# First contexts in three key parts, sums of a strip ahead of the next maximum, and last stores waited for one stage later

**Trace summary.** The page is one execution under the profiler, slowest core; times in us unless marked ns, Lnnn a source line. Parts: engine busy times, 40 slices in busy tenths (PEclk is TensorE's granted clock), DMA queues, the critical chain, the costliest instruction groups (busy, mean ns, idle before and its releaser), DMA issues. The chain is left out here.

```text
span 2291.5 us, 54453 instructions
## 1 busy us (share of the span) xinstructions
PE 2096.8 (92%) x22906; PEld 1260.3 (55%) x22906; DVE 1497.6 (65%) x2543; ACT 1110.7 (48%) x2351; POOL 53.5 (2%) x109
## 2 busy tenths in 40 slices
PE   6999999999998699999997798999679999999987
PEld 4667667676676133333334566776425555555553
DVE  4543543544434799999971666666568888888846
ACT  3433433433333288888883122222117777777731
POOL 0000000000000000000000000000000000000000
PEclk9999999999999699999998999999869999999987
DMA  7665655456452434445312113110143344434210
GB/s 264 230 146 162 203 165 169 163 168 209 135 155 109 94 82 102 129 96 152 92 45 82 31 25 73 22 21 14 20 74 74 70 97 84 80 89 91 52 39 32
DMA packets 149813, 237.00 MB, mean 103 GB/s; under 512 B 77482, under 2 KB 91618, under 8 KB 149570
## 3 DMA queue, kind: packets, MB, share of 16 engines
q1 hardware_dynamic: 149570, 233.53, 37.8%
HBM read 151.50 MB, written 79.07 MB: 101 GB/s over the span
## 5 line engine op out<-in xcount | busy, mean ns | idle before, releaser
L1671 DVE TENSOR_REDUCE xa_mxp<-xa_mps 128x1 f32<-128x500 f32 (+1 forms) x1024 | 799.0, 834 | 107.8 <-PE xa_mps L1525 96.4
L1647 ACT ACTIVATE xa_p<-xa_sps 128x448 f32<-128x448 f32 (+1 forms) x1536 | 731.2, 546 | 243.3 <-PE xa_sps L1580 229.7
L1566 PE MATMUL xa_ops<-xa_p,xa_v 128*32 128x224 f32 (+1 forms) x4608 | 314.7, 361 | 3.8 <-issue 0.4
L215 PE MATMUL kv_vps<-kv_whi,kv_chi 128*128 128x256 f16 (+1 forms) x768 | 211.7, 276 | 0.6 <-ACT kv_vout L251 0.2
L215 PE MATMUL kv_vps<-kv_wlo,kv_chi 128*128 128x256 f16 (+1 forms) x768 | 211.6, 275 | 0.0
L215 PE MATMUL kv_vps<-kv_whi,kv_clo 128*128 128x256 f16 (+1 forms) x768 | 211.4, 275 | 0.0
L289 DVE SCALAR_TENSOR_TENSOR kv_klo<-kv_kps,kv_khi 128x500 f16<-128x500 f32 x96 | 65.1, 678 | 218.8 <-ACT kv_khi L242 218.8
L1525 PE MATMUL xa_mps<-fw_kst,fw_qst 104*32 104x500 f16 (+3 forms) x960 | 156.4, 410 | 35.1 <-PEq L43 27.2
L1580 PE MATMUL xa_sps<-fw_qst,fw_kst 50*128 50x224 f16 (+3 forms) x1536 | 178.9, 264 | 3.2 <-ACT xa_p L1647 3.0
L1580 PE MATMUL xa_sps<-xa_qst,xa_kst 50*128 50x224 f16 (+3 forms) x1536 | 175.7, 261 | 5.3 <-ACT xa_p L1647 3.2
L242 ACT ACTIVATE kv_khi<-kv_kps 128x500 f16<-128x500 f32 x96 | 56.4, 587 | 250.1 <-PE kv_kps L205 249.0
(11 more groups left out here) (172 smaller groups left out, 2660.9 us busy)
## 6 DMA issues: line engine op xcount, KB each, us to landing
kv_ctx<-in_ctxT SPq DMA_DIRECT2D x64, 750.0 KB, 8.8
scr_v<-kv_vout SPq DMA_DIRECT2D x32, 824.0 KB, 6.2
scr_k<-kv_khi SPq DMA_DIRECT2D x64, 375.0 KB
xa_v<-scr_v SPq DMA_DIRECT2D x24, 824.0 KB, 5.0
scr_k<-kv_klo SPq DMA_DIRECT2D x32, 375.0 KB
fw_kst<-scr_k SPq DMA_DIRECT2D x32, 281.2 KB, 4.7
xa_kst<-scr_k SPq DMA_DIRECT2D x32, 281.2 KB, 4.7
fw_kst<-scr_k SPq DMA_DIRECT2D x16, 562.5 KB, 6.0
```

Of the source, the lines that this page charges most:

```text
L215: mm = pe.matmul(self.vps[m % self.NB][0:rows, 0:256], c[:, k, m * CH:m * CH + rows], w[:, k, 256:512], start=(t == 0 and k == 0), stop=(t ...
L1566: mm = pe.matmul(ops[32 * c:32 * c + 32, 0:QG], v[u][0:n, (k * G + 4 * h + c) * VS:(k * G + 4 * h + c) * VS + 32], p[0:n, unit % PR, s * Q ...
L1647: nc.scalar.activation(p[0:rows, n % PR, :], sps[n % SR][0:rows, 0:QP], ACT.Exp).then_inc(p_sb, 1)
L1671: return nc.vector.tensor_reduce(dst, src, AX.X, ALU.max)
```

**Starting point.**

| What | us |
|---|---|
| time, median of 3 runs | 2292.29 |
| the profiled execution's own time | 2293.41 |
| its span | 2291.5 |
| TensorE (PE) busy in the span | 2096.8 (92%) |
| VectorE (DVE) busy | 1497.6 (65%) |
| ScalarE (ACT) busy | 1110.7 (48%) |
| PE waits in 42 to 720 us for the scaled strip (L573 for L703) | 25.8 in 13 waits, longest 2.3 |
| PE waits in 42 to 720 us for a low half (L205 for L265) | 4.1 in 8 waits |
| a low half of 1500 columns, VectorE (L265) | 1.72 |
| mask, maximum, subtraction of a strip, VectorE (L691, L694, L695) | 0.68, 0.69, 0.69 |
| sum, reciprocal, scaling of a strip, VectorE (L700, L701, L703) | 0.68, 0.20, 0.69 |
| exponential of a strip, ScalarE (L781) | 0.63 |
| high half of 1500 columns, ScalarE (L221) | 1.45 |
| low halves of the weights done, VectorE (L273) | 9.83 |
| second transition: last store issued, next stage's first product | 1671.32, 1677.70 |

**Computes.**

```python
x = _layernorm(x + _L0_attn_ref(x, Wq, bq, Wk, bk, Wv, bv, Wo, bo))      # 32 heads of 16
x = _layernorm(x + _L0_xattn_ref(x, ctx, ctx, Wq, Wk, Wv, Wo))           # 8 key/value heads
x = _layernorm(x + _L0_ffn_ref(x, ...))
x = _layernorm(x + _L1_attn_ref(x, ...))                                 # rotary, causal
x = _layernorm(x + _L1_xattn_ref(x, ctx, ctx, ..., mask))
x = _layernorm(x + _L1_ffn_ref(x, ...))
```

**Modification.**

1. Stage 1 loads, splits and uses the first context in three parts of 500 columns, each with four chunks, instead of four chunks of 1500 columns; the first keys of layer 0 wait for their own part only.
2. In layer 0's self-attention VectorE does the sums and the scaling of strip r - 1 ahead of the mask and maximum of strip r instead of behind them. ScalarE's exponential of strip r moves from slot 9 + 3r to slot 10.6 + 3r.
3. Stages 1 and 3 no longer wait at their ends for the last stores of keys, values, x and q. The semaphores of these stores belong to an arena that lives on into the next stage, where SyncE waits for them ahead of its first store of maxima. The tiles that the last stores read (`x1`, `qhi`, `qlo`) are placed earlier in the arena.

```diff
@@ ContextProjection @@
+    FIRST = KC * (PT - 1)
     def setup_sync(self, sp):
         sp.dma_start(self.w32[:, :, :], wcols(self.io["wkv"])).then_inc(self.w_in, 16)
-        for k in range(KC):
-            self.load_chunk(sp, 0, k)
+        for part in range(PT):
+            cols = slice(part * NP, (part + 1) * NP)
+            for k in range(KC):
+                sp.dma_start(self.ctx32[:, k, cols], self.io["ctxT"][0, k * 128:(k + 1) * 128, cols]).then_inc(self.part_in[part][k], 16)
...
     def finish_sync(self, sp):
-        sp.wait_ge(self.k_out, 96 * B)
-        sp.wait_ge(self.v_out, 32 * B)
+        pass
...
     def tensor(self, pe, i):
-                if m == 0:
-                    pe.wait_ge(self.lo_done, KC * n + KC)
                 layer, part = m // PT, m % PT
+                if n == 0 and layer == 0:
+                    pe.wait_ge(self.lo_done, KC * (part + 1))
+                elif m == 0:
+                    pe.wait_ge(self.lo_done, self.FIRST + KC * n + KC)
...
     def setup_scalar(self, act):
-        for k in range(KC):
-            act.wait_ge(self.ctx_in[k], 16)
-            self.split_hi(0, 0, k)
+        for part in range(PT):
+            for k in range(KC):
+                act.wait_ge(self.part_in[part][k], 16)
+                self.split_hi(0, k, slice(part * NP, (part + 1) * NP))
...
     def setup_vector(self, dve):
-        for k in range(KC):
-            dve.wait_ge(self.hi_done, k + 1)
-            self.split_lo(0, k)
+        for part in range(PT):
+            for k in range(KC):
+                dve.wait_ge(self.hi_done, KC * part + k + 1)
+                self.split_lo(0, k, slice(part * NP, (part + 1) * NP))
@@ SelfAttention @@
     def finish_sync(self, sp):
-        sp.wait_ge(self.s["x_out"], 112 * TILES)
+        pass
...
         for r in range(5):
             yield at + 8 + r * self.pace
+            if r >= 1 and L0:
+                sums(r - 1)
             if r < 4:
                 mask_and_maximum(r)
-            if r >= 1:
+            if r >= 1 and not L0:
                 sums(r - 1)
...
             if r < 4:
-                yield at + 9 + r * self.pace
+                yield at + (10.6 if self.layer == 0 else 9) + r * self.pace
                 act.wait_ge(s["s_sub"], 4 * i + r + 1)
@@ cross_attention, sync @@
+            for sem, count in fw.stores:
+                sp.wait_ge(sem, count)
             sp.wait_ge(m_red, fill_number(1, special) + 1)
             maximum_out(0, 0)
```

More of the change, by code:

```diff
@@ L38, in __init__ @@
         self.nc, self.ctx, self.tag, self.side, self.sems = nc, ctx, tag, side, []
+        self.stores = []
         ctx.callback(self.give_back)
@@ L124, with __init__ @@
     SPLITS = (7, 10, 13, 16)
-    def __init__(self, nc, a, io, scr):
+    def __init__(self, nc, a, io, scr, late):
         self.nc, self.io, self.scr = nc, io, scr
@@ L143, in __init__ @@
         self.ctx_in = [a.sem(f"ctx_in{k}") for k in range(KC)]
+        self.part_in = [[a.sem(f"part_in{p}_{k}") for k in range(KC)] for p in range(PT)]
         self.hi_done, self.lo_done = a.sem("hi_done"), a.sem("lo_done")
@@ L146, in __init__ @@
         self.v_ps, self.v_sb = a.sem("v_ps"), a.sem("v_sb")
-        self.k_out, self.v_out, self.ones = a.sem("k_out"), a.sem("v_out"), a.sem("ones")
+        self.k_out, self.v_out, self.ones = late.sem("k_out"), late.sem("v_out"), a.sem("ones")
+        late.stores += [(self.k_out, 96 * B), (self.v_out, 32 * B)]
         self.programs = {"sync": self.sync, "tensor": self.tensor, "scalar": self.scalar,
                          "vector": self.vector, "gpsimd": self.gpsimd}
+    FIRST = KC * (PT - 1)
     def load_chunk(self, sp, n, k):
@@ L163, in sync @@
             for k in range(KC):
-                sp.wait_ge(self.lo_done, k + 1)
+                sp.wait_ge(self.lo_done, self.FIRST + k + 1)
                 self.load_chunk(sp, 1, k)
@@ L175, in sync @@
                     yield 18 * u + slot + 1
-                    sp.wait_ge(self.lo_done, KC * (n + 1) + k + 1)
+                    sp.wait_ge(self.lo_done, self.FIRST + KC * (n + 1) + k + 1)
                     self.load_chunk(sp, n + 2, k)
@@ L217, in tensor, with split_hi @@
                 mm.then_inc(self.v_ps, 1)
-    def split_hi(self, n, u, k):
-        self.nc.scalar.activation(self.chi[u][:, k, :], self.ctx32[:, k, :], ACT.Copy).then_inc(self.hi_done, 1)
+    def split_hi(self, u, k, cols=slice(0, SK)):
+        self.nc.scalar.activation(self.chi[u][:, k, cols], self.ctx32[:, k, cols], ACT.Copy).then_inc(self.hi_done, 1)
     def setup_scalar(self, act):
@@ L259, in scalar, with split_lo @@
                         act.wait_ge(self.w_lo, KC)
[L260 to L265, removed]
+                    act.wait_ge(self.ctx_in[k], 16 * (n + 1))
+                    self.split_hi(1 - u, k)
+    def split_lo(self, u, k, cols=slice(0, SK)):
+        self.nc.vector.tensor_tensor(self.clo[u][:, k, cols], self.ctx32[:, k, cols], self.chi[u][:, k, cols],
                                      ALU.subtract).then_inc(self.lo_done, 1)
@@ L294, in vector @@
                 if not (is_last(self, i) and u == 1):
-                    dve.wait_ge(self.hi_done, KC * (n + 1) + k + 1)
+                    dve.wait_ge(self.hi_done, self.FIRST + KC * (n + 1) + k + 1)
                     self.split_lo(1 - u, k)
@@ L340, with __init__ @@
 class SelfAttention:
-    def __init__(self, nc, a, io, scr, layer, lag, x_src=None, x_tile=None, x_ready=None):
+    def __init__(self, nc, a, io, scr, layer, lag, late, x_src=None, x_tile=None, x_ready=None):
         self.nc, self.scr, self.layer, self.lag = nc, scr, layer, lag
@@ L365, in __init__ @@
         self.KT = KT = 4 if L0 else 1
+        self.x1 = a.sb("x1", [128, D])
+        self.qhi, self.qlo = a.sb("qhi", [128, 512], F16), a.sb("qlo", [128, 512], F16)
         self.wq = a.sb("wq", [128, KC, NQ])
@@ L412, in __init__ @@
         self.attT = a.sb("attT", [128, KC, 128])
-        self.y, self.x1 = a.sb("y", [128, D]), a.sb("x1", [128, D])
+        self.y = a.sb("y", [128, D])
         self.q32 = self.y if layer == 0 else a.sb("q32", [128, 512])
-        self.qhi, self.qlo = a.sb("qhi", [128, 512], F16), a.sb("qlo", [128, 512], F16)
         self.pad = a.sb("pad", [1, 1])
@@ L429, in __init__ @@
                  "chain_back", "xr_sb", "keep_ps", "keep_sb", "sin_sb", "rot_ps"]
-        self.s = {n: a.sem(n) for n in names}
+        self.s = {n: late.sem(n) if n == "x_out" else a.sem(n) for n in names}
+        late.stores.append((self.s["x_out"], 112 * TILES))
         self.x_ready, self.x_count = (self.s["x_in"], 16) if x_src is not None else (x_ready, 1)
@@ L819, in __init__ @@
     def __init__(self, nc, a, io, scr, layer):
-        self.io, self.scr, self.layer, self.masked = io, scr, layer, layer == 1
+        self.io, self.scr, self.layer, self.masked, self.stores = io, scr, layer, layer == 1, a.stores
         masked = self.masked
@@ L1311, in _, with context_and_self_attention, after_cross_and_self_attention @@
         run_rounds(pool, "gpsimd", parts, rounds)
-def context_and_self_attention(nc, io, scr, fw):
+def context_and_self_attention(nc, io, scr, fw, late):
     with ExitStack() as ctx:
-        kv = ContextProjection(nc, Arena(nc, ctx, "kv", "right"), io, scr)
-        sa = SelfAttention(nc, Arena(nc, ctx, "sa0", "right"), io, scr, 0, 0, x_src=(io["x"], io["xT"]))
+        kv = ContextProjection(nc, Arena(nc, ctx, "kv", "right"), io, scr, late)
+        sa = SelfAttention(nc, Arena(nc, ctx, "sa0", "right"), io, scr, 0, 0, late, x_src=(io["x"], io["xT"]))
         fw.k_ready, fw.q_ready = (kv.k_out, 96), (sa.s["x_out"], 112)
         woven_phase(nc, ctx, [kv, sa, fw], TILES)
-def after_cross_and_self_attention(nc, io, scr, ff, fw):
+def after_cross_and_self_attention(nc, io, scr, ff, fw, late):
     with ExitStack() as ctx:
         ff.take_banks(Arena(nc, ctx, "ff0"))
-        sa = SelfAttention(nc, Arena(nc, ctx, "sa1", "right"), io, scr, 1, 1, x_tile=ff.x2[0], x_ready=ff.s["x2_sb"])
+        sa = SelfAttention(nc, Arena(nc, ctx, "sa1", "right"), io, scr, 1, 1, late, x_tile=ff.x2[0], x_ready=ff.s["x2_sb"])
         ff.x2_used = sa.s["xr_sb"]
@@ L1778, in decoder_kernel @@
     with ExitStack() as left, ExitStack() as right:
-        fw = FirstWindow(nc, Arena(nc, left, "fw0", "left"), io, scr, 0)
-        context_and_self_attention(nc, io, scr, fw)
+        late = Arena(nc, left, "fw0", "left")
+        fw = FirstWindow(nc, late, io, scr, 0)
+        context_and_self_attention(nc, io, scr, fw, late)
         ff = AfterCross(nc, Arena(nc, right, "ff0", "right"), io, scr, 0, 1, None)
@@ L1783, in decoder_kernel @@
         left.close()
-        fw = FirstWindow(nc, Arena(nc, left, "fw1", "left"), io, scr, 1)
-        after_cross_and_self_attention(nc, io, scr, ff, fw)
+        late = Arena(nc, left, "fw1", "left")
+        fw = FirstWindow(nc, late, io, scr, 1)
+        after_cross_and_self_attention(nc, io, scr, ff, fw, late)
```

**After the run.** The kernel now needs 1.1% less time.

The kernel after takes 2266.7 us (median of 4 runs, 2264.6 to 2267.92); the one before 2292.45 us (4 runs, 2291.22 to 2293.83). The ratio is 0.9886, 95% interval 0.9872 to 0.9901: 25.8 us or 1.1% less. The profiled execution took 2264.6 us with a span of 2262.7, so the two traces differ by 28.8 us, 3 us more than the medians; the profiled execution of the kernel after was the fastest of its four.

A forecast was written before the change was run, and what follows sets the result against it. The prediction took TensorE to set the time in all four places that change. Savings of 4.8 (start), 14 (rounds) and 7 us (transitions), about 26 us, gave 2266 us, range 2256 to 2280.

The forecast's parts named there:

- Start: Start of stage 1: low halves of 500 columns let TensorE's first context product begin earlier, about 4.8 us won.
- Rounds: First-stage rounds: exponential moved behind the high half removes the VectorE-ScalarE loop; 1.8 us a round, about 14 us in eight.
- Transitions: Ends of stages 1 and 3: not waiting for the last stores to land saves 3.5 us each, 7 us.
- The way to a slower kernel: First-stage rounds: later maxima delay exponentials, ScalarE holds value copies, TensorE stands 38 us in all: 2318 us; chance of slower 0.03.

**Why the prediction was right.**

The forecast was 2266 us, measured were 2266.7. The mechanisms held: a wait at the start, a loop of two engines in the rounds, stores waited for at two transitions. That the time came out within 1 us is partly luck. The forecast's terms make 26 us and the medians differ by 25.8, but the stretches read off the two traces make 28.4, and the term of the rounds was put together too simply.

- **Main cause.** In the first stage ScalarE's fixed order closed a loop with VectorE: a low half, then the mask and maximum of a strip, then the exponential that waited for it (3.13 us at one place), and behind the exponential on ScalarE the next high half, which the next low half needs. The loop turned once in 6.08 us and set the pace of the low halves, while TensorE waited. Moving the exponential behind the high half cuts this loop; VectorE's own work for a strip then sets 5.24 us. With this move alone the kernel took 2278.5 us, 13.3 less, and a round 87.97 us instead of 90.08; with the sums ahead as well it took 2277.7 and 87.81. This is the larger part of the 25.8 us. With the first context in three parts and the late store waits alone the kernel took 2281.9 us, 9.9 less.
- **The sums ahead are not the cause.** Alone they make the kernel 40 us slower (2332.3 us), although TensorE's waits for the scaled strips shrink from 25.8 to 3.9 us: they lengthen the loop to 7.63 us, which makes about 25 of the 40, and most of the rest goes with a low clock behind it (an estimate, last section). With them put back behind the mask in the kernel after, the round is 0.16 us longer and the kernel 3.95 us slower than the kernel after beside it, of which 2 to 3 us stay open. The prediction had the sums in VectorE's sum of work and gave the gain to the exponential; that was so.
- **Start, forecast 4.8 us.** The first product came 5.25 us earlier, as the low halves of 500 columns took 0.60 us, and TensorE had no wait before the second part.
- **Rounds, forecast 14 us.** The step was two shorter periods, 2 x 0.65 us, and an earlier first high half, 0.5, in each of eight rounds. The period came out at 5.24 us where 5.4 was forecast, so 2 x 0.84, and the first high half 0.6: 2.27 us a round, 18 us. The 5.4 was a sum of rounded durations (5.35 as they stand in the trace), and an instruction of VectorE begins up to 0.1 us before the one ahead of it has ended: a low half of 1.72 us began at 145.01, the mask behind it at 146.65. What the step left out is a new wait: in the second round ScalarE may not overwrite the value tile before its store has landed, and TensorE's wait for that grew from 0.25 to 2.13 us. In the five traces of kernels with the later exponential this wait was 2.1 to 5.2 us, in the three with the earlier one 0.4 at most. The net is 16.0 us in the traces. Two misses of opposite sign made the forecast look better than its terms.
- **Transitions, forecast 7 us.** The forecast put 6.2 us between the end of the last store's issue and the next stage's first product, where its own rows give 6.44, and estimated that 3.5 of them would go. 6.44 and 6.38 us became 2.57 and 3.12: 7.1 us. No run tells this from the start: together they are 12.4 us in the traces and 9.9 in the medians of the kernel that has only these two.
- **The way to a slower kernel** was that exponentials held ScalarE while value copies waited and TensorE's two output banks filled, priced at 1.6 us on three strips a round. This wait exists, but 0.96 us long and at most once a round; at the other strips TensorE shows none. With the sums ahead alone, where the exponential waits 4.69 us, TensorE stood 2.3 us sixteen times.

The Trainium skill, page "TensorE: Matmul & The Clock Gate", section "Architectural detail: the array is 16× 32×32, not 1× 128×128", says that the queues of ScalarE and VectorE are strictly first in, first out. The traces agree: with the sums ahead alone the high half at 156.15 stood behind an exponential that waited 4.69 us.

**What to carry to other kernels.**

When an engine with two jobs waits in one of them, follow the wait around: if it comes back to the same engine, it is a loop, and the order of the jobs can set the period. Here three orders gave 6.08, 5.24 and 7.63 us. Put the job that others wait for ahead of the one that waits. The consumer's wait in the profile (25.8 us for scaled strips) names the place where the delay arrives; removing that wait by itself moved it elsewhere, and the kernel took 40 us longer. And a store that only has to land before its semaphore is cleared or its source overwritten can be waited for one stage later: 3.9 and 3.3 us at the two barriers here.

**What the runs showed that was not expected.**

In the kernel before the granted clock of TensorE fell to half for about 3.4 us in three of the eight rounds of the first stage, each time close to the end of the 2.29 us wait for a scaled strip, from 0.1 us ahead of it to 1.2 us behind. The same wait stood in the other five rounds without a fall; what decides is open. Windows of the kernel before (start and end, length, busy time of PE, PEld, DVE, ACT and POOL, then PEclk, DMA share and GB/s):

```profile
329.00:332.80 3.80, 1.51 (x15) 1.15 (x13) 2.94 (x6) 2.75 (x5) 0.00 (x0) 1.00 0.90 268
332.90:336.30 3.40, 3.40 (x18) 2.42 (x16) 3.33 (x5) 0.70 (x3) 0.00 (x0) 0.50 0.93 304
336.40:340.00 3.60, 3.29 (x30) 2.80 (x28) 2.78 (x4) 3.02 (x6) 0.00 (x0) 1.00 0.87 350
```

It cost nothing. The transposes of this round and the next context's keys (timeline):

```profile
331.64 0.66 PE L573 MATMUL sa_bank<-sa_ident,sa_sc 128*128 128x128 f32 x4 [2.29 <-DVE sa_sc L703]
...
340.20 1.02 PE L205 MATMUL kv_kps<-kv_chi,kv_whi 128*128 128x500 f16 x4 [0.51 <-DVE kv_clo L265]
```

From 331.64 to 340.20 it is 8.56 us, exactly as from 150.39 to 158.95 in a round at the full clock. Whole rounds agree: 90.08 us for one with a slow stretch, 90.06 for one without. The slow products only filled the wait of 1.49 us before the second transposes, which is missing here. That is why the waits for scaled strips were 13 and not 16. It is also part of why TensorE's busy time fell by 10.4 us with as many products as before: three stretches of 3.4 us at half the clock hold some 5 us more of busy time, an estimate. What the rest is stays open. In the kernel with the sums ahead alone a low stretch stands in each of the eight rounds, about 6.8 us long, and it seems to cost time, since it reaches into the next context's keys, which stand behind the waits of the strips. Windows of that kernel:

```profile
160.00:164.60 4.60, 2.03 (x17) 1.47 (x15) 2.85 (x5) 1.61 (x3) 0.00 (x0) 1.00 1.06 191
164.70:167.00 2.30, 1.22 (x7) 0.77 (x5) 1.74 (x2) 1.64 (x4) 0.00 (x0) 0.53 1.02 220
...
168.00:171.40 3.40, 3.40 (x10) 1.21 (x9) 2.52 (x4) 0.63 (x1) 0.00 (x0) 0.50 1.06 216
```

Keys from 167.04 to 171.4 at half the clock lose about 2.2 us, an estimate. That is near the 2.4 us by which its round grew beyond what the longer loop explains (5.5 us in all, 3.1 of them the loop). The Trainium skill, page "TensorE: Matmul & The Clock Gate", section "What's actually happening", gives the clock two levels, 1.2 and 2.4 GHz. The traces agree: the rows show 1.00 and 0.50 in these stretches, and 0.53 where a window takes in an edge.

In the kernel after the rounds from 25 us on kept 1.00 in this trace; in a second trace of it one such stretch stood in the second round, about 1.1 us behind a wait of 2.9 us for the value store. The other kernels with the later exponential show one stretch each in the same round, at waits of 2.4, 4.0 and 5.2 us for that store.
